# A changed head: four raw products for tile 0, VectorE for tile 2, and weights summed by DMA

**Profiler page.** How to read it: one execution, slowest core, us unless ns; L and a number is a source line. 1 busy time by engine, 2 the same in 40 slices (tenths; PEclk the granted TensorE clock), 3 DMA queues, 4 the chain that set the end, 5 groups by cost and what they waited for, 6 DMA issues and landing times.

```text
span 1340.4 us, 17071 instructions
## 1 busy us (share of the span) xinstructions
PE 1333.8 (100%) x5878; PEld 1100.1 (82%) x5878; DVE 1027.7 (77%) x1665; ACT 789.4 (59%) x1370; POOL 388.6 (29%) x368
## 2 busy tenths in 40 slices
PE   9999999999999999999999999999999999999998
PEld 7888887888888888888888888888878888888887
DVE  8888799958898688966889668896789967665343
ACT  6644566645675466664667546675466754566432
POOL 1013254502443023530245312542134510232000
PEclk9999999999999999999999999999999999999999
DMA  7764378777777677875778767686767866667661
GB/s 243 194 154 151 64 209 214 200 209 209 183 208 193 199 208 194 207 199 191 205 191 224 183 212 201 191 215 182 223 173 203 212 182 207 160 192 164 172 195 48
DMA packets 140070, 253.52 MB, mean 189 GB/s; under 512 B 13648, under 2 KB 37456, under 8 KB 139984
## 3 DMA queue, kind: packets, MB, share of 16 engines
q1 hardware_dynamic: 122032, 201.43, 46.8%
q0 software_dynamic: 17376, 49.29, 22.3%
q10 hardware_dynamic: 576, 1.72, 0.3%
HBM read 189.34 MB, written 63.05 MB: 188 GB/s over the span
## 4 chain that ended last, share of the span: by engine, by line
PE 91%; DVE 6%; issue 1%; ACT 1%; DMA 1%; POOL 0%; DVEq 0%; ACTq 0%; POOLq 0%
PE po L650 16%; PE po L648 16%; PE po L649 16%; PE ph L632 14%; PE ph L636 14%; PE ph L634 14%; DVE yl L1266 1%; DVE W2s L1294 1%; DVE y L1284 0%; DVE gl L1351 0%; DVE W2l L1302 0%; DVE y L1280 0%; DVE y L1254 0%; DVE y L1249 0%; PE po L604 0%
## 5 line engine op out<-in xcount | busy, mean ns | idle before, releaser
L648 PE MATMUL po<-W2h,gh 128*128 128x512 f32 x1020 | 396.8, 389 | 0.0
L650 PE MATMUL po<-W2h,gl 128*128 128x512 f32 x1020 | 396.8, 389 | 0.0
L649 PE MATMUL po<-W2l,gh 128*128 128x512 f32 x1020 | 396.8, 389 | 0.0
L632 PE MATMUL ph<-yh,W1h 128*128 128x512 f32 x896 | 349.1, 390 | 1.8 <-DVE ph L1336 1.4
L634 PE MATMUL ph<-yl,W1h 128*128 128x512 f32 x896 | 348.6, 389 | 0.0
L636 PE MATMUL ph<-yh,W1l 128*128 128x512 f32 x896 | 348.6, 389 | 0.0
L650 PEld LDWEIGHTS po<-W2h,gl 128*128 128x128 f32 x1020 | 191.5, 188 | 39.7
L649 PEld LDWEIGHTS po<-W2l,gh 128*128 128x128 f32 x1020 | 191.5, 188 | 39.8
L648 PEld LDWEIGHTS po<-W2h,gh 128*128 128x128 f32 x1020 | 191.5, 188 | 39.6
L632 PEld LDWEIGHTS ph<-yh,W1h 128*128 128x128 f32 x896 | 168.2, 188 | 38.8 <-DVE ph L1336 2.4
L636 PEld LDWEIGHTS ph<-yh,W1l 128*128 128x128 f32 x896 | 168.2, 188 | 34.9
(11 more groups left out here) (120 smaller groups left out, 1464.8 us busy)
## 6 DMA issues: line engine op xcount, KB each, us to landing
W2s<-in_w_dram SPq DMA_DIRECT2D x124, 256.0 KB, 3.3
R<-in_w_dram POOLq DMA_DIRECT2D x62, 512.0 KB, 7.5
uv_scratch<-UVs SPq DMA_DIRECT2D x112, 256.0 KB, 4.5
UVs<-uv_scratch SPq DMA_DIRECT2D x112, 256.0 KB, 3.7
X<-in_xT_dram SPq DMA_DIRECT2D x56, 390.0 KB, 4.5
xr<-in_x_dram SPq DMA_DIRECT2D x16, 1024.0 KB, 5.5
xr<-in_b_dram POOLq DMA_DIRECT2D x16, 1024.0 KB, 10.4
out_dram<-xr SPq DMA_DIRECT2D x64, 256.0 KB, 2.5
```

Of the source, the lines that this page charges most:

```text
L632: e.matmul(bank[:, :], W1h[:, f, blk, wc], yh[:, q, c, :], start=first and c == 0, stop=False, skip_group_check=not first)
L648: e.matmul(po[t][:, :], gh[:, lt, st], W2h[:, k, :], start=i == 0 and lt == 0, stop=False)
L649: e.matmul(po[t][:, :], gh[:, lt, st], W2l[:, k, :], start=False, stop=False)
L650: return e.matmul(po[t][:, :], gl[:, lt, st], W2h[:, k, :], start=False, stop=i == NI - 1 and lt == 1)
```

**Starting point.**

| what | before |
|---|---|
| time, median of 3 runs | 1343.32 us (1342.73 to 1345.28) |
| the profiled execution's own time | 1342.11 us |
| its span | 1340.4 us |
| granted TensorE clock, mean | 0.999 |
| TensorE matmul busy | 1333.8 us (100%) |
| VectorE busy | 1027.7 us (77%) |
| ScalarE busy | 789.4 us (59%) |
| GpSimd busy | 388.6 us (29%) |
| chain that ended last, by engine | PE 91%, DVE 6%, issue 1%, ACT 1%, DMA 1% |

**Task.**

```python
def cond(y, zX, zY, zR):              # reflect padding at the edges
    lap_x = left - 2.0 * y + right    # along channels
    lap_y = up - 2.0 * y + down       # along tokens
    return zX * lap_x + zY * lap_y + zR * y * (1.0 - y)

def ffn(x, W1, b1, W2, b2, scale):
    lt = x[:, 1:17]; even, odd = lt[:, ::2], lt[:, 1::2]
    m1 = (even[:, :4, :, None] * odd[:, :4, None, :]).reshape(B, 2048, 512)
    m2 = (even[:, 4:, :, None] * odd[:, 4:, None, :]).reshape(B, 512, 2048)
    h = einsum('bsd,hd->bsh', x, W1) + scale * einsum('bsd,bhd->bsh', x, m1) + b1
    h = gelu(h, approximate=False)
    return einsum('bsh,oh->bso', h, W2) + scale * einsum('bsh,boh->bso', h, m2) + b2

out = x + ffn(cond(x, zX, zY, zR), W1, b1, W2, b2, scale)
```

**Patch.** Tile 0 gets four raw products (left, right, up, down) and its centre by ScalarE and a multiply on VectorE, as tile 1 does. Tile 2 is built on VectorE, and the two sums of tile 3 on GpSimd. The first pair is multiplied tile by tile in quarters of 128 columns. For the second pair ScalarE writes the outer product where its weights will lie, and a DMA adds the weights there, in place of a plain load and a fold on VectorE. The first two operand parts are rounded and subtracted tile by tile. One ScalarE step for the scratch row, one outer product and one fold change places in their queues.

```diff
-            for i in range(2):
-                e.dma_start(UVs[:, 2 * i:2 * i + 2, :].rearrange("p h q -> p (h q)"), w1[i]).then_inc(d_raw[i], 16)
+            e.dma_start(flat(UVs[:, 0:2, :]), w1[0]).then_inc(d_raw0, 16)
...
+            def sums3():
+                mid, up, down, left, right = x_at(0, 3)
+                st, sd = sums_at(0, 3)
+                e.wait_ge(d_x[3], 16)
+                e.wait_ge(s_mt, 1)
+                e.tensor_tensor(sd, up, down, ALU.add).then_inc(s_md, 1)
+                e.tensor_tensor(st, left, right, ALU.add).then_inc(s_mt, 1)
+
             def add_W1(b, i):
                 f = i % 2
                 e.wait_ge(s_outer, summed(b, i))
+                if (b, i) == (0, 1):
+                    e.dma_start(flat(UVs[:, 2:4, :]), w1[1], accum_op=ALU.add).then_inc(d_raw1, 16)
+                    return
...
-            for i in range(2, NI):
+            sums3()
+            for i in range(1, NI):
...
-                for d, k, src in ((1, 1, left), (1, 1, right), (0, 2, up), (0, 2, down), (3, 3, mid)):
-                    e.wait_ge(s_dg, k)
-                    mm = e.matmul(four(po[0][:, :]), DG[:, d, :], src, start=src is left, stop=src is mid)
+                for d, src in ((1, left), (1, right), (0, up), (0, down)):
+                    e.wait_ge(s_dg, 2 - d)
+                    mm = e.matmul(four(po[0][:, :]), DG[:, d, :], src, start=src is left, stop=src is down)
...
+            def sums1():
+                st, sd = sums_at(0, 1)
+                e.wait_ge(s_st1, 1)
+                e.matmul(four(po[1][:, :]), DG[:, 1, :], st, start=True, stop=False)
+                e.wait_ge(s_sd1, 1)
+                return e.matmul(four(po[1][:, :]), DG[:, 0, :], sd, start=False, stop=True)
...
+            def pair0(n):
+                e.wait_ge(s_tile, n + 1)
+                full(ph[2], 1, A11, n, True)
+                mm = full(ph[2], 3, A12, n, False)
+                if n == 3:
+                    mm.then_inc(s_plain, 1)
+                full(ph[0], 0, A11, n, True)
+                mm = full(ph[0], 2, A12, n, False)
+                if n == 3:
+                    mm.then_inc(s_p3, 1)
...
-            for n in (1, 2):
-                tokens0(n)
-                channels0(n).then_inc(s_sten, 1)
+            sums1().then_inc(s_sten, 1)
             even_row(1)
+            e.wait_ge(s_fold1, 1)
+            pair0(0)
             even_row(2)
-            e.wait_ge(s_fold1, 1)
-            e.wait_ge(s_tile, 2)
-            full(ph[2], 1, A11, 0, True)
-            full(ph[2], 3, A12, 0, False)
-            full(ph[0], 0, A11, 0, True)
-            full(ph[0], 2, A12, 0, False)
-            e.wait_ge(s_tile, 4)
-            full(ph[2], 1, A11, 1, True)
-            full(ph[2], 3, A12, 1, False).then_inc(s_plain, 1)
-            full(ph[0], 0, A11, 1, True)
-            full(ph[0], 2, A12, 1, False).then_inc(s_p3, 1)
-
-            e.wait_ge(s_outer, 2)
-            e.wait_ge(s_yh[0], 1)
-            e.wait_ge(s_yh[1], 1)
+            for n in range(1, 4):
+                pair0(n)
+
+            e.wait_ge(s_yht, 4)
             e.wait_ge(s_w1hB, 1)
-            for bank, lt in ((ph[3], 1), (ph[1], 0)):
+            for bank, lt, rows in ((ph[1], 0, 2), (ph[3], 1, 3)):
...
+            def part0_h(n):
+                e.wait_ge(s_tile, n + 1)
+                e.activation(first4(yh0, n), ytile(n), ACT.Copy).then_inc(s_yht, 1)
...
-                    row = ph[3][:, 256 * f:256 * f + 256]
-                    e.wait_ge(s_row, 2)
+                    row = (po[2] if i == 1 else ph[3])[:, 256 * f:256 * f + 256]
+                    if i == 1:
+                        to = UVs[:, 2:4, :].rearrange("p h (a q) -> p (h a) q", a=2)
+                    e.wait_ge(s_row, 1 if i == 1 else 2)
...
-            square(0)
+            e.wait_ge(s_zc, 4)
+            scaled(0, 0)
             scaled(0, 1)
             diagonals(0)
             scaled(0, 2)
+            diagonals(1)
+            outer(0, 1)
             scaled(0, 3)
-            diagonals(1)
             diagonals(2)
-            e.wait_ge(d_N, 16)
-            e.activation(nW, nM[:, 128:384], ACT.Identity, bias=zc[:, 1, 8:9], scale=zc[:, 0, 8:9]).then_inc(s_nw, 1)
             outer(0, 2)
+            outer(0, 3)
+            part0_h(0)
+            part0_h(1)
             e.wait_ge(s_row, 3)
             e.activation(EB2[:, :, :].rearrange("p a q -> p (a q)"), po[3][:, :], ACT.Copy).then_inc(s_rows2, 1)
-            outer(0, 3)
-            part_h(0, 0)
-            part_h(0, 1)
+            part0_h(2)
+            part0_h(3)
             w1h_plain(1)
...
+            e.wait_ge(d_N, 16)
+            e.activation(nW, nM[:, 128:384], ACT.Identity, bias=zc[:, 1, 8:9], scale=zc[:, 0, 8:9]).then_inc(s_nw, 1)
             w1h_plain(2)
...
-            outer(0, 4)
 
             for i in range(1, 7):
                 w2h(0, 2 * i + 1)
                 ghL(0, 0, i)
-                if 1 < i < 5:
+                if i < 5:
...
+            def part0_l(n):
+                e.wait_ge(s_yht, n + 1)
+                e.tensor_tensor(first4(yl0, n), ytile(n), first4(yh0, n).bitcast(f32), ALU.subtract).then_inc(s_ylt, 1)
...
-            tokens0(1)
-            channels0(1)
-            tokens0(2)
-            channels0(2)
+            sums1()
+            mul(0, 0)
+            sums0(2)
             tile0(0)
+            fold0()
             mul(0, 1)
-            sums0(3)
             tile0(1)
-            fold_W1(0)
             mul(0, 2)
-            tile0(2)
+            fin(0, 2)
+            tile(0, 2)
             mul(0, 3)
             fin(0, 3)
             tile(0, 3)
-            fold_W1(1)
-            part_l(0, 0)
-            part_l(0, 1)
+            part0_l(0)
+            part0_l(1)
             w1l_plain(1)
+            part0_l(2)
+            part0_l(3)
             glE(0, 0, 0)
...
             mul(0, 4)
             glE(0, 0, 1)
+            w2l(0, 2)
             fold(0, 3, 0, 4)
-            w2l(0, 2)
```

More of the change, by code:

```diff
@@ L28, in adaln_ffn_kernel @@
             x0 = early.enter_context(nc.sbuf_tensor("x0", [128, 8, 1024], f32))
-            DG = early.enter_context(nc.sbuf_tensor("DG", [128, 4, 128], f32))
+            DG = early.enter_context(nc.sbuf_tensor("DG", [128, 3, 128], f32))
             wz = early.enter_context(nc.sbuf_tensor("wz", [128, 256], mybir.dt.bfloat16))
@@ L87, in adaln_ffn_kernel @@
         s_S1, s_S2, s_S3, s_S4 = sems("s_S1 s_S2 s_S3 s_S4")
-        s_sd, s_st = sems("s_sd1 s_sd2"), sems("s_st1 s_st2")
+        s_sd1, s_st1, s_yht, s_ylt = sems("s_sd1 s_st1 s_yht s_ylt")
         s_yh = sems(" ".join(f"s_yh{s}" for s in range(7)))
@@ L91, in adaln_ffn_kernel @@
         d_pk, d_N, d_ep, d_xs = sems("d_pk d_N d_ep d_xs")
-        d_raw, d_keep, d_back = sems("d_raw0 d_raw1"), sems("d_keep0 d_keep1"), sems("d_back0 d_back1")
-        s_rows2, d_f1, d_f2 = sems("s_rows2 d_f1 d_f2")
+        d_keep, d_back = sems("d_keep0 d_keep1"), sems("d_back0 d_back1")
+        s_rows2, d_f1, d_f2, d_raw0, d_raw1 = sems("s_rows2 d_f1 d_f2 d_raw0 d_raw1")
         d_e1, d_e2, d_td, d_us, d_vs, d_xr, d_xa = sems("d_e1 d_e2 d_td d_us d_vs d_xr d_xa")
@@ L107, in summed @@
         def summed(b, i):
-            return 8 * b + i - 1
+            return 8 * b + i
         def quads(b, i):
@@ L113, in parts @@
         def parts(b, s):
-            return b + 1 if s in (0, 1, 5, 6) else b
+            return b + 1 if s > 4 else b
         def steps(b, h, i):
@@ L152, in at_sum @@
         def at_sum(b, n):
-            return 8 * b + n - 2
+            return 8 * b + n - 1
         def at_mul(b, n):
-            return 8 * b + n
+            return 8 * b + n + 1
         def at_fin(b, n):
-            return 8 * b + n - 2
+            return 8 * b + n - 1
         def at_tile(b, n):
@@ L188, in adaln_ffn_kernel, with first4 @@
         parts_of = (A11, A12, S1, A11, A12, A21, A22)
+        def first4(y_, n):
+            return y_[:, 0:2, :, 128 * n:128 * n + 128].rearrange("p s c q -> p (s c) q")
         def yh_at(s):
@@ L550, in _ @@
             diagonal(0, zt[:, 0, 0:1]).then_inc(s_dg, 1)
-            e.wait_ge(s_zc, 4)
-            diagonal(3, zc[:, 1, 0:1]).then_inc(s_dg, 1)
-            for i in range(2, NI):
+            sums3()
+            for i in range(1, NI):
                 add_W1(0, i)
@@ L601, in raw0 @@
                 e.wait_ge(d_x[0], 16)
-                for d, k, src in ((1, 1, left), (1, 1, right), (0, 2, up), (0, 2, down), (3, 3, mid)):
-                    e.wait_ge(s_dg, k)
-                    mm = e.matmul(four(po[0][:, :]), DG[:, d, :], src, start=src is left, stop=src is mid)
-                return mm
[L607 to L613, removed]
+                for d, src in ((1, left), (1, right), (0, up), (0, down)):
+                    e.wait_ge(s_dg, 2 - d)
+                    mm = e.matmul(four(po[0][:, :]), DG[:, d, :], src, start=src is left, stop=src is down)
+                return mm
```

(84 more changed lines are left out.)

**After the run.** The kernel needs nearly the same time, 0.16% less.

The changed kernel takes 1340.96 us (median of 22 executions, 1340.11 to 1343.1), the kernel before 1343.13 us beside it (22 executions, 1341.59 to 1345.61). The ratio is 0.9984 with a 95% interval of 0.9978 to 0.999: about 2.2 us less. The forecast was 0.6 us less, and the time lies just under its range.

A forecast was written before the change was run, and what follows sets the result against it. The prediction took TensorE to set the time, with the head counting by its earlier entry. Entry some 0.9 us earlier, 0.4 us taken back and little from the move gave 0.5 to 0.8 us less: 1342.7 us, range 1341.0 to 1344.6.

The forecast's parts named there:

- TensorE bounds the head: Whole head: TensorE sets the time, so the change counts only by how much earlier TensorE can enter its steady stream.
- ScalarE sets the entry, and TensorE idles a microsecond: Second pair's weights: ScalarE's queue ends their rounding near 21.0 us, so TensorE idles about a microsecond before the operand products.
- TensorE ready at 19.4 us: Head: with 2.6 us of passes removed, TensorE's own work would bring the operand products from 21.95 us to 19.4 us.
- the forecast entry of 21.05 us: Start of the second pair's operand products: TensorE enters them some 0.9 us earlier than the 21.95 us of before.
- 0.4 us taken back by VectorE: Second step: VectorE's low weights come near 34.4 us, just when TensorE asks for them, costing 0.4 us of the gain.
- the late sum: Second pair's summing DMA lands after 21 us, products and VectorE slip by 4 us, time 1347 us; the strongest counter-case.
- the move behind the row is worth little: Near 44 us: moving the outer product behind the scratch row removes a tight spot and is worth little.

**Why the prediction missed.**

**The main cause.** The changed kernel is 2.2 us faster because TensorE arrives earlier at the product of the third pair, from which on both kernels run the same products in the same order: at 42.32 and 42.62 us in two traces, against 44.19 and 44.80 us in two traces of the kernel before, on average 2.0 us. Two parts of the change make that together. TensorE has 2.6 us less of stencil passes in the head, so that the split products begin 1.2 to 2.3 us earlier; and an outer product that waits for a row from memory was moved behind the next weights in ScalarE's queue, so that it no longer holds up those weights and VectorE, which needs them. The first part alone brings TensorE no earlier to the third pair: with all of the change but the move it stood there at 44.40 us, and the kernel took 1343.11 us. Nor does the second: with the move alone, and a long warm-up, it stood there at 45.14 us, and the kernel took 1342.70 us. With both the kernel took 1341.92 us in that session, where the kernel before took 1343.38 us. The time from the first split product to the third pair shows it apart from the warm-up: it was 22.24 and 21.98 us in the kernel before and 21.97 us with the move alone, but 23.48 us with all but the move and 21.88 and 21.87 us with both. So the move is worth 0 to 0.3 us behind the old head and 1.6 us behind the new one. The times alone, whose intervals hold no change for either part, would not tell this from two parts that add up.

**Right in part: TensorE bounds the head.** The prediction said that the change counts by how much earlier TensorE enters its steady stream. When three products, 2.6 us, were put back into the changed head behind the start of the first pair, the split products began 2.8 us later and the time rose by 2.3 us, to 1344.23 us. But that holds only from the first pair on. In both traces of the changed kernel the first pair began 0.05 us after the fold of its weights on VectorE, which had waited for their load; it landed at 10.64 and 10.95 us, and TensorE stood idle for it (0.67 us in the second trace). By these two chains, taking still more passes from TensorE ahead of the first pair would have gained nothing there; no run tests it.

**Wrong: ScalarE sets the entry, and TensorE idles a microsecond.** The prediction put a third outer product of 1.57 us into a wait of 1.75 us on ScalarE, moved a step of 0.58 us away, and still had the rounding of the weights start near 19.9 us, as before, and end near 21.0 us. Its own terms don't give that: the wait and the moved step free 2.33 us, so the rounding comes 0.76 us earlier. Measured, the outer products behind that wait began at 13.30 us, not 14.54 us, the rounding began at 18.84 us, 0.94 us earlier than before, and ended at 19.90 us, and TensorE, which had not waited for ScalarE, ran its first pair until 20.44 us. A tenth or two more of a microsecond can be lost by adding row lengths, because rows that follow each other in ScalarE's queue overlap: a copy of 0.63 us is followed after 0.47 us, eight steps of 3.00 us after 2.86 us. The Trainium skill states the same of profiled instructions (Perfetto Trace Analysis, Optimizing Scalar/DVE Operations): the part of one's latency in which its write is acknowledged overlaps with the next; the trace agrees, by 0.14 and 0.16 us in these two rows.

**Wrong in size: TensorE ready at 19.4 us.** By its own work and waits it was ready at 20.44 us. Three things that the sum had at nothing took the microsecond: the first stencil product started 0.36 us later than in the trace of before (5.18 us, not 4.82 us), TensorE waited 0.26 us for the folded weights, and the first pair in quarters took 7.17 us, where in halves it had taken 6.72 us. TensorE was ready a microsecond later and ScalarE a microsecond earlier than forecast; that the forecast entry of 21.05 us still lies near the measured 20.44 us is luck.

**Wrong: 0.4 us taken back by VectorE.** The second step's low weights were said to come near 34.4 us, just when asked for. They started at 32.57 us and were done at 33.25 us, 0.9 us ahead of TensorE. Most of this is the change's own exchange in VectorE's queue, which the sum left out: these low weights now come ahead of a fold that takes 1.05 us there. The rest is that VectorE was 0.34 us ahead by then, because ScalarE's rounded weights came earlier. By an estimate from these rows, with the fold still ahead the low weights would have been done at 34.30 us, 0.14 us after TensorE asks at 34.16 us; no run shows it.

**Didn't come: the late sum.** The way to 1347 us was a summing DMA that lands after 21 us. It landed at 17.9 to 18.8 us in four traces of the new head, and ScalarE could round in time.

**Wrong: the move behind the row is worth little.** This is the step that cost the forecast most. The wait that the move removes is only 0.4 us in the kernel before, a "tight spot" to the prediction, and it was priced as one. But that wait marks a floor: VectorE's chain from the row in memory ended at 44.14, 44.29 and 44.35 us in the three traces without the move, while TensorE's split products began anywhere from 20.92 to 22.82 us. With that move undone in the changed kernel TensorE entered its stream early, at 26.49 us, and still stood at 44.40 us; the time went up by 1.2 us. The chain of the kernel before had shown it: it runs from the scratch row's store at 29.64 us through the broadcast load to TensorE at 44.19 us, without a break.

**Wrong: one trace taken for the head's timing.** The warm-up of the trace of before ended early. In two further traces with the old head the split products began at 22.82 and 23.17 us, in place of 21.95 us (ScalarE's wait for TensorE's row, 1.75 us in the first trace, was 2.47 and 2.93 us); in the three traces with the new head and no work put back, at 20.44 to 20.92 us. So the earlier entry is worth 1.2 us where the warm-up is short (21.95 to 20.75 us) and 1.9 to 2.3 us where it is long (22.82 and 23.17 to 20.92 us), not the 0.9 us of the forecast. Most executions may lie on either side; seven traces don't say how often.

**Still open.** In the stream behind 45 us TensorE's gaps (distances between starts beyond the usual 0.227 us) sum to 2.8 and 4.3 us in two traces of the kernel before and to 5.6 and 6.0 us in two of the changed one. Some come and go: a gap near 106 to 110 us was 1.1 and 1.9 us with the change and nought and 2.4 us without it, and one of 1.4 us stood at 976 us in one trace of before. Another of 1.4 us stood near 323 us in both traces of the changed kernel and in none of the other five, so it may come with the earlier stream. Both profiled executions of the changed kernel were about 2 us longer than its median, and what TensorE gains by the third pair is lost again behind it in them: they took 1343.1 and 1343.71 us, those of the kernel before 1342.11 and 1344.14 us. So how much of the 2.0 us a typical execution gives back later isn't settled by these traces; the medians put the net at 1.5 to 2.2 us.

**What to carry to other kernels.**

A short wait on the bounding engine can be the visible tip of a floor: before pricing a change that lets that engine arrive earlier, follow the chain behind each of its small waits back to where it starts, and ask whether that start moves too. To say when an engine's queue is through, put every term of the change into one sum from the starts of its rows: the wait that is filled, the step that is moved away, and the order in which two steps change places. When a head's bounding engine gets less work, look for what it meets next; here it was a load. For a gain of a microsecond or two take the head's timing from more than one trace.

**What the runs showed of the hardware.**

TensorE's warm-up, twenty matmuls of 128x256 in bfloat16, took from 3.73 to 4.45 us in seven traces. They start 0.21 us apart, and in three traces, from a moment that differs between executions, 0.11 us apart, a factor of two as between the levels of 1.2 and 2.4 GHz; in the four traces with 4.45 us all twenty run at the slow pace. Before the pace rose the engine ran nothing but these matmuls and, in those four traces, the first one or two float32 passes behind them. The granted clock reads 1.00 for 0.8 to 4.0 us, where every start of before's trace up to 4.0 us is at the slow pace, so that column doesn't show it. Where the slow pace lasts longest it reaches into the head: ten passes of 128x512 took 5.08 us, not 4.46 us. The pace rose near 4.2 us in the first trace of before. With only the outer product moved, the first pass behind the warm-up took 0.85 us from start to start, the second 0.63 us and the next ones 0.43 us, so by an estimate from these the pace rose near 6.7 us. The Trainium skill (TensorE: Matmul & The Clock Gate, Part 1, What you observe) puts the run-to-run difference of that moment at half a microsecond either way; the spread here is wider, 2.5 us. At half pace that is worth 1.25 us, and the old head's entry moved by 1.22 us with it (21.95 to 23.17 us).

The new head hardly passes that on. Its first pair began at 12.38 to 12.99 us in four traces, because it waits there for folded weights when TensorE is early (their load landed at 10.6 to 11.1 us), and the old head's at 15.23 to 16.45 us in three.

The DMA that adds a weight block to one in the core's memory took 5.5 to 7.0 us from issue to landing in four traces, and a row stored to memory and loaded back by broadcast 6.8 us in the trace of before (29.64 to 36.42 us).
